# A graph kernel on one core: two nodes or edges in each transpose and product, a bias laid into PSUM beforehand, input loads on two queues

**Profiler page.** The page is one execution under the profiler, slowest core; times in us unless marked ns, Lnnn a source line. Parts: engine busy times, 40 slices in busy tenths (PEclk is TensorE's granted clock), DMA queues, the critical chain, the costliest instruction groups (busy, mean ns, idle before and its releaser), DMA issues. The chain is left out here.

```text
span 2772.5 us, 22941 instructions
## 1 busy us (share of the span) xinstructions
PE 1219.6 (44%) x4597; PEld 819.1 (30%) x4597; DVE 1848.4 (67%) x3677; ACT 857.1 (31%) x1585; POOL 1823.8 (66%) x1607
## 2 busy tenths in 40 slices
PE   4687823544443443443436535433433433433300
PEld 4576711222221221221224413322322322322200
DVE  6868866556466565566576578776776776776663
ACT  1223205555465464565532211111111111111111
POOL 1000037777777777777777177777777777777776
PEclk9555555555555555555556556655656656656555
DMA  2334333434443443444434132221222222221110
GB/s 65 90 105 111 105 77 84 134 103 120 127 116 107 130 116 109 130 116 110 134 85 132 53 127 85 86 79 64 87 76 67 87 76 67 86 76 53 61 46 12
DMA packets 91815, 255.95 MB, mean 92 GB/s; under 512 B 31782, under 2 KB 39047, under 8 KB 91771
## 3 DMA queue, kind: packets, MB, share of 16 engines
q1 hardware_dynamic: 41403, 183.66, 21.3%
q0 software_dynamic: 50368, 71.78, 10.6%
HBM read 157.76 MB, written 102.23 MB: 94 GB/s over the span
## 5 line engine op out<-in xcount | busy, mean ns | idle before, releaser
L572 POOL DMA_INDIRECT area<-rows,gi x1176 | 1349.8, 1148 | 406.3 <-issue 382.9
L620 POOL DMA_INDIRECT out<-area,place x392 | 457.8, 1168 | 119.4 <-issue 119.4
L765 PE MATMUL psR<-area,row_t 128*98 128x512 f16 (+1 forms) x896 | 303.1, 505 | 477.1 <-DVE area L1191 424.4
L670 PE MATMUL psP<-V,vT 65*125 65x40 f32 (+1 forms) x1586 | 322.8, 392 | 103.1 <-ACT vT L831 90.2
L670 PEld LDWEIGHTS psP<-V,vT 65*125 65x125 f32 (+1 forms) x1586 | 315.5, 309 | 122.3 <-ACT vT L831 101.5
L765 PEld LDWEIGHTS psR<-area,row_t 128*98 128x98 f16 x896 | 142.6, 174 | 632.4 <-DVE area L1191 437.4
L748 PE MATMUL psR<-area 128*128 128x392 f16 x392 | 198.8, 507 | 296.3 <-ACT area L872 256.2
L908 ACT ACTIVATE area<-area 128x896 f32<-128x896 f32 x84 | 79.8, 950 | 582.9 <-DVE area L1270 429.7
L1333 DVE TENSOR_TENSOR sc<-area 128x280 f32<-128x280 f32 x28 | 12.7, 455 | 366.2 <-DMA area<-rows,gi 366.1
L895 ACT ACTIVATE ex<-dl 128x28 f32<-128x28 f32 x56 | 12.6, 226 | 758.9 <-DVE dl L1354 758.9
L872 ACT ACTIVATE area<-iota_h,half_hi 128x392 f16<-128x392 f16 x392 | 237.6, 606 | 0.0
(11 more groups left out here) (269 smaller groups left out, 2261.8 us busy)
## 6 DMA issues: line engine op xcount, KB each, us to landing
rows<-area SPq DMA_DIRECT2D x50, 787.5 KB
area<-tail_digits SPq DMA_DIRECT2D x28, 896.0 KB, 4.4
rows<-area SPq DMA_DIRECT2D x28, 735.0 KB, 3.5
area<-rows SPq DMA_DIRECT2D x28, 735.0 KB, 4.1
area<-rows SPq DMA_DIRECT2D x25, 787.5 KB
area<-rows,gi POOLq DMA_INDIRECT x1176
head_xs<-area SPq DMA_DIRECT2D x28, 448.0 KB, 2.5
area<-head_xs SPq DMA_DIRECT2D x28, 448.0 KB, 4.9
```

Source lines behind the costliest of these rows:

```text
L572: pool.indirect_dma_start(out=to[:, b, k, 0:tab.shape[1]], out_offset=None, in_=tab, in_offset=bass.IndirectOffsetOnAxis(ap=gi[:, b, n, k: ...
L620: pool.indirect_dma_start(out=out, out_offset=bass.IndirectOffsetOnAxis(ap=place[:, b, k:k + 1].bitcast(U32), axis=0), in_=rowO[:, b, k, 0 ...
L670: te.matmul(psP[0:parts, k // half, (k % half) * w:(k % half + 1) * w], vT[:, k * P:k * P + parts], V[:, 0:w], start=True, stop=True)
L765: te.matmul(psR[g % 2][0:HH, 0:w], row_t[:, n, c, :], hot_lo[:, c, 4 * g * P:4 * g * P + w], start=c == 0 and n == 0, stop=c == HB - 1 and ...
```

**Old kernel.**

| | before |
|---|---|
| median of 3 runs | 2763.65 us (2762.7 to 2765.12) |
| the profiled execution | 2774.79 us, span 2772.5 us |
| mean granted TensorE clock | 0.566 of full speed |
| VectorE busy | 1848.4 us (67%) |
| GpSimd busy | 1823.8 us (66%) |
| TensorE busy (matmuls / weight loads) | 1219.6 us (44%) / 819.1 us (30%) |
| ScalarE busy | 857.1 us (31%) |
| first gather begins | 387.5 us |
| last gather of hop 1 / first gather of hop 2 | 1535.7 us / 1598.2 us |

**Reference program.**

```python
def _agg(ent, rel, head, tail, etype, fc_w, fc_b):
    a_input = jnp.concatenate([ent[head], ent[tail]], axis=-1)
    e_input = jnp.sum((a_input @ fc_w.T + fc_b) * rel[etype], axis=-1)
    e = jax.nn.leaky_relu(e_input, negative_slope=0.2)
    m = jax.ops.segment_max(e, head, num_segments=n)
    exp_e = jnp.exp(e - m[head])
    denom = jax.ops.segment_sum(exp_e, head, num_segments=n)
    alpha = exp_e / denom[head]
    agg = jax.ops.segment_sum(ent[tail] * alpha[:, None], head, num_segments=n)
    return agg + ent
ent = x
for _ in range(2):
    ent = _agg(ent, relation_emb, head, tail, edge_type, fc_w, fc_b)
    ent = ent / jnp.maximum(jnp.linalg.norm(ent, axis=-1, keepdims=True), 1e-12)
return layernorm(x + ent)
```

**Patch.**

- Transposes take two nodes (or edges) at a time, 128 values instead of 64 or 65, and products multiply them by a V of 128 x 80 with two blocks on its diagonal. There are 8 of each for a node chunk instead of 16, and 7 for an edge chunk instead of 14.
- The bias no longer enters by a row of ones in `vT`: ScalarE copies it into the PSUM banks before each set of products (`bias_in`), and the products add onto it (`start=False`).
- The rows of hop 1 go to a tile `done_x`, from which TensorE reads pairs; ScalarE copies them to `rowO`.
- Heads and types are loaded by one queue, tails and weights by another (issued by ScalarE), each in three pieces (120 partitions, 7 and 1) instead of two (127 and 1). VectorE waits for each as it needs it. ScalarE, not VectorE, copies V.
- Sorted keys are stored and reloaded before the sorted types, and VectorE waits for the types later.
- `NODE_HALVES`, before the 14 turns, goes from 12, 14, 17, 20, 23, 26, 29, 32, 35, 38, 41, 44, 47, 50 to 16, 16, 19, 20, 24, 25, 29, 31, 35, 37, 41, 44, 48, 50.

The core of the diff, with its indentation cut by eight and the declarations of semaphores left out:

```diff
-w_sb = sb("w_sb", [C, 2 * C])
+w_sb = sb("w_sb", [C, 2, 2, C])
-V = sb("V", [CO, 2 * R])
+V = sb("V", [P, 4 * R])
+bias_row = sb("bias_row", [P, 2 * R])
...
-vT = sb("vT", [CO, KN * P])
+done_x = sb("done_x", [P, 2, K, C])
+vT = sb("vT", [P, KN // 2 * P])
...
+def edges_in(eng, a, n, done):
+    for lo, hi in ((0, PS), (PS, full)):
+        eng.dma_start(raw[lo:hi, n, :], a[lo * T:hi * T].rearrange("(p t) -> p t", t=T)).then_inc(done, 16)
+    eng.dma_start(raw[full:P, n, 0:rest], a[full * T:E].rearrange("(p t) -> p t", p=1)).then_inc(done, 16)
 def turns(step):
...
-NODE_HALVES = [min(2 * NCN, 12 + n * 38 // 13) for n in range(14)]
+NODE_HALVES = list(itertools.accumulate((16, 0, 3, 1, 4, 1, 4, 2, 4, 2, 4, 3, 4, 2)))
...
 @block.sync
 def _(sp):
-    for n, a in enumerate((src, dst, etype)):
-        sp.dma_start(raw[0:full, n, :], a[0:full * T].rearrange("(p t) -> p t", t=T)).then_inc(s_load if n else s_src, 16)
-        sp.dma_start(raw[full:P, n, 0:rest], a[full * T:E].rearrange("(p t) -> p t", p=1)).then_inc(s_load if n else s_src, 16)
-    sp.dma_start(w_sb[:, :], fc_w).then_inc(s_load, 16)
-    with nc.allow_non_contiguous_dma(reason="a small transposed weight"):
-        sp.dma_start(relT[:, :], rel.rearrange("r c -> c r")).then_inc(s_load, 16)
-        sp.dma_start(bias_c[:, :], fc_b.rearrange("(c a) -> c a", a=1)).then_inc(s_load, 16)
-    sp.dma_start(sorted_keys[NPAD:NPAD + 1].rearrange("(p t) -> p t", p=1), lastkey[:, :]).then_inc(s_load, 16)
-    sp.dma_start(rows0[N:N + P, :], zeros[:, 0:WE]).then_inc(s_load, 16)
-    sp.dma_start(rows0[N + P:NPAD, :], zeros[0:NPAD - N - P, 0:WE]).then_inc(s_load, 16)
+    edges_in(sp, src, 0, s_src)
+    edges_in(sp, etype, 2, s_typ)
...
+    sp.dma_start(sorted_keys[NPAD:NPAD + 1].rearrange("(p t) -> p t", p=1), lastkey[:, :]).then_inc(s_pad, 16)
+    sp.dma_start(rows0[N:N + P, :], zeros[:, 0:WE]).then_inc(s_pad, 16)
+    sp.dma_start(rows0[N + P:NPAD, :], zeros[0:NPAD - N - P, 0:WE]).then_inc(s_pad, 16)
     def nodes(i, static):
...
-    sp.wait_ge(s_sorted, 2)
-    sp.dma_start(sorted_types.rearrange("(p t) -> p t", t=SF), kinds[0:SP_, :]).then_inc(s_store, 16)
-    sp.wait_ge(s_store, 32)
+    sp.wait_ge(s_store, 16)
+    sp.wait_ge(s_pad, 48)
-    sp.dma_start(type_h[:, :], sorted_types.rearrange("(p t) -> p t", t=T)).then_inc(s_again, 16)
+    sp.wait_ge(s_sorted, 2)
+    sp.dma_start(sorted_types.rearrange("(p t) -> p t", t=SF), kinds[0:SP_, :]).then_inc(s_kstore, 16)
+    sp.wait_ge(s_kstore, 16)
+    sp.dma_start(type_h[:, :], sorted_types.rearrange("(p t) -> p t", t=T)).then_inc(s_kagain, 16)
...
-    sp.wait_ge(s_load, 16 * 10)
...
-    gp.memset(vT[C:CO, :], 1.0).then_inc(s_set, 1)
-    gp.memset(V[C:CO, :], 0.0).then_inc(s_set, 1)
-    pool.wait_ge(s_load, 16 * 10)
+    gp.memset(V[:, :], 0.0).then_inc(s_set, 1)
+    gp.memset(bias_row[:, :], 0.0).then_inc(s_set, 1)
+    pool.wait_ge(s_wts, 16 * 4)
...
-    pool.wait_ge(s_load, 16 * 10)
+    pool.wait_ge(s_pad, 48)
...
     def weights():
-        pe.wait_ge(s_load, 16 * 10)
+        pe.wait_ge(s_wts, 16 * 4)
-        te.matmul(psM[0:C, 0:R], w_sb[:, C:2 * C], relT[:, :], start=True, stop=True).then_inc(s_bc, 1)
-        te.matmul(psM[0:C, R:2 * R], w_sb[:, 0:C], relT[:, :], start=True, stop=True).then_inc(s_bc, 1)
+        for n in range(2):
+            te.matmul(psM[:, n * R:(n + 1) * R], w_sb[:, 1 - n, :, :].rearrange("o n c -> o (n c)"), relT[:, :],
+                      start=True, stop=True).then_inc(s_bc, 1)
+    def open_banks():
+        for n in range(2):
+            te.matmul(psP[:, n, 0:KN // 2 * 2 * R], ones[:, :], zeros[:, 0:KN // 2 * 2 * R], start=True,
+                      stop=True).then_inc(s_v2, 1)
     def transposes(row, n, parts, w, tr):
...
-    def products(n, parts, w, pr):
-        half = -(-n // 2)
+    def products(n, parts, c, pr):
+        w = 2 * R * c // C
-            te.matmul(psP[0:parts, k // half, (k % half) * w:(k % half + 1) * w],
-                             vT[:, k * P:k * P + parts], V[:, 0:w], start=True, stop=True)
+            te.matmul(psP[0:parts, k // KT, (k % KT) * w:(k % KT + 1) * w], vT[0:c, k * P:k * P + parts], V[0:c, 0:w],
+                      start=False, stop=True, skip_group_check=True)
...
-        for t in range(0, KN, KT):
+        for t in range(0, KN // 2, KT):
-                last = te.transpose(psT[0:C, t // KT, (k - t) * P:(k - t) * P + PN], xs[0:PN, j % 2, k, :],
-                                    ident[0:PN, 0:PN])
+                last = te.transpose(psT[:, t // KT, (k - t) * P:(k - t) * P + PN],
+                                    xs[0:PN, j % 2, 2 * k:2 * k + 2, :].rearrange("p k c -> p (k c)"), ident[0:PN, 0:PN])
     def node_products(j):
-        if j > 0:
-            pe.wait_ge(s_nb, j)
-        products(KN, PN, 2 * R, s_npr)
+        pe.wait_ge(s_pre, j + 1)
+        products(KN // 2, PN, 2 * C, s_npr)
     def node_half(n):
...
+    open_banks()
-    pe.wait_ge(s_mat, 1)
+    pe.wait_ge(s_v2, 5)
...
-        pe.wait_ge(s_mat, 1 + n + 1)
+        pe.wait_ge(s_mat, n + 1)
     def project(j, b):
-        transposes(lambda k: rowO[:, b, k, 0:CO], K, P, CO, s_tr)
+        transposes(lambda k: done_x[:, b, 2 * k:2 * k + 2, :].rearrange("p k c -> p (k c)"), G, P, 2 * C, s_tr)
-        if not (isinstance(j, int) and j == 0):
-            pe.wait_ge(s_out, j)
-        products(K, P, 2 * R, s_pr)
+        pe.wait_ge(s_pre, NCN + 1 + j)
+        products(G, P, 2 * C, s_pr)
     def count(j, static, half):
...
     for h in range(2):
-        pe.wait_ge(s_mat, 4 + 3 * h + 1)
+        pe.wait_ge(s_mat, 3 + 3 * h + 1)
-        pe.wait_ge(s_mat, 4 + 3 * h + 2)
+        pe.wait_ge(s_mat, 3 + 3 * h + 2)
-        pe.wait_ge(s_mat, 4 + 3 * h + 3)
+        pe.wait_ge(s_mat, 3 + 3 * h + 3)
-            transposes(lambda k: rowO[:, 0, k, 0:CO], 1, P, CO, s_tr)
+            transposes(lambda k: rowO[:, 0, k, 0:C], 1, P, C, s_tr)
-            pe.wait_ge(s_out, NCH)
-            products(1, P, 2 * R, s_pr)
+            pe.wait_ge(s_pre, NCN + 1 + NCH)
+            products(1, P, C, s_pr)
             def ahead(i, static):
...
 @block.scalar
 def _(act):
+    act.wait_ge(s_clean, 1)
+    edges_in(act, dst, 1, s_dst)
+    for n in range(2):
+        act.dma_start(w_sb[:, :, n, :], fc_w.rearrange("o (h c) -> o h c", h=2)).then_inc(s_wts, 16)
+    with nc.allow_non_contiguous_dma(reason="a small transposed weight"):
+        act.dma_start(relT[:, :], rel.rearrange("r c -> c r")).then_inc(s_wts, 16)
+        act.dma_start(bias_c[:, :], fc_b.rearrange("(c a) -> c a", a=1)).then_inc(s_wts, 16)
+    act.wait_ge(s_set, 9)
+    act.wait_ge(s_bc, 3)
+    sc_.copy(V[0:C, 0:2 * R], psM[0:C, 0:2 * R]).then_inc(s_v2, 1)
+    sc_.copy(V[C:P, 2 * R:4 * R], psM[C:P, 0:2 * R]).then_inc(s_v2, 1)
+    sc_.copy(bias_row[:, R:2 * R], psM[:, 2 * R:3 * R]).then_inc(s_v2, 1)
+    act.wait_ge(s_v2, 5)
+    def bias_in():
+        sc_.copy(psP[:, :, 0:KN // 2 * 2 * R].rearrange("p n (k r) -> p n k r", r=2 * R),
+                 bias_row[:, :].unsqueeze(1).unsqueeze(1).to_broadcast([P, 2, KN // 2, 2 * R])).then_inc(s_pre, 1)
+    bias_in()
     def copies(tr, done, out_sem, n, w, parts, link_sem, rows):
...
-    NB, NBN = -(-K // KT), -(-KN // KT)
+    NB, NBN = -(-G // KT), -(-KN // 2 // KT)
     def node(j):
...
-            o = vT[0:C, t * KT * P:(t + 1) * KT * P].rearrange("p (k q) -> p k q", q=P)[:, :, 0:PN]
-            sc_.copy(o, psT[0:C, t, :].rearrange("p (k q) -> p k q", q=P)[:, :, 0:PN]).then_inc(
+            o = vT[:, t * KT * P:(t + 1) * KT * P].rearrange("p (k q) -> p k q", q=P)[:, :, 0:PN]
+            sc_.copy(o, psT[:, t, :].rearrange("p (k q) -> p k q", q=P)[:, :, 0:PN]).then_inc(
...
+        act.wait_ge(s_nb, j + 1)
+        bias_in()
     def node_square(j, b):
...
-        sc_.copy(rowO[:, b, :, B0:WE].rearrange("p (n k) r -> p n k r", n=2),
-                 psP[:, :, 0:K // 2 * 2 * R].rearrange("p n (k r) -> p n k r", r=2 * R)).then_inc(s_out, 1)
+        for n in range(2):
+            k0, k1 = 2 * KT * n, min(2 * KT * (n + 1), K)
+            last = sc_.copy(rowO[:, b, k0:k1, B0:WE],
+                            psP[:, n, 0:(k1 - k0) * 2 * R].rearrange("p (k r) -> p k r", r=2 * R))
+        last.then_inc(s_out, 1)
+        act.wait_ge(s_out, j + 1)
+        bias_in()
...
-                copies(s_tr, j * NB, s_trc, K, vT, P, s_act, CO)
+                act.wait_ge(s_v, j + 1)
+                if not static:
+                    act.wait_ge(s_dump[b], 16 * i)
+                sc_.copy(rowO[:, b, :, 0:C], done_x[:, b, :, :]).then_inc(s_act, 1)
+                copies(s_tr, j * NB, s_trc, G, vT, P, s_act, 2 * C)
         def pair(i, static, chunk=chunk):
...
-            copies(s_tr, NCH * NB, s_trc, 1, vT, P, s_act, CO)
+            copies(s_tr, NCH * NB, s_trc, 1, vT, P, s_act, C)
...
-    dve.wait_ge(s_src, 32)
-    dve.wait_ge(s_load, 16 * 10)
+    dve.wait_ge(s_src, 48)
     link(ve.tensor_tensor(t_key[:, :], t_src[:, :], heads, ALU.add))
```

(30 more changed lines are left out.)

**Forecast.** GpSimd's gathers were taken to set the pace outside the sort, with gains before the first gather and between the hops. 20 + 47 + 2 + 5 = 74 us, from 2763.65 to about 2690 us, range 2670 to 2710 us.

**Outcome.** Faster: a run takes 3.3% less time than it did.

| | before | after |
|---|---|---|
| median of 8 runs | 2764.39 us (2756.19 to 2767.76) | 2672.62 us (2665.95 to 2678.01) |
| ratio, 95% interval | | 0.9669 (0.9655 to 0.9684) |
| the profiled execution, span | 2774.79, 2772.5 us | 2674.76, 2672.6 us |

A forecast was written before the change was run, and what follows sets the result against it.

The forecast's parts named there:

- Waits at the turns: In the sort, VectorE's 58.8 us of waits at seven turns of the keys fall to some 10: about 47 us gained.
- one price: In the sort, TensorE's products of a node chunk take 6.94 us in a piece, keeping VectorE waiting at the turns.
- Start: Before the first gather, keys begin near 10 us, not 30.57: 20 us gained, and 0.4 us from weight copies leaving VectorE.
- Two queues and in pieces: At the start, heads and tails loaded on two queues and in pieces let the keys begin near 10 us: 20 us.
- Keys ahead of types: After the sort, keys no longer wait for the types' trip through DRAM: about 2 us gained.
- Between the hops: In GpSimd's 52.5 us wait, half of the last chunk's transposes (4.24 us) and products (6.19 us) goes: about 5 us gained.
- Inside hop 1: GpSimd's gathers set the pace, some 41 us a chunk; halving TensorE's work there should be worth almost nothing.
- The other side that was feared: In hop 1, added ScalarE copies and the bias wait cost 3.5 us in 28 chunks, 98 us: 2788 us; slower, chance 0.02.

**Why the prediction was right, and where its steps were off.**

The kernel became 91.8 us faster (2764.39 to 2672.62 us, ratio 0.9669, 0.9655 to 0.9684); 74 us, to 2690 us, within 2670 to 2710 us, were forecast, so the result lies near the lower end of the range. The main cause is the one named: VectorE no longer waits for TensorE at the turns of the keys in the sort, 58.8 us before and 0 after. The second is the earlier start of the sort, 22.8 us. In the two traces all steps together gave 99.9 us, some 8 us of which belong to the two executions that were traced.

1. **Waits at the turns: 47 us forecast, 58.8 us measured.** The mechanism was right, the size low, because 10 us were expected to stay. The forecast credited halved work and new placing together and left their shares open. The runs show that either part alone does most of it. The kernel before with only the new placing waited 18.0 us at the turns and took 2731.42 us, 35 us less than before (ratio 0.9874). The changed kernel with only the placing put back waited 17.1 us and took 2685.83 us, 13 us more than the change (11 us by the ratios to before). So either part removes some 41 of the 58.8 us, and both together all of it. The waits stood at the second of two turns that are only a few sort steps (1 to 7) apart: the old placing put 2 or 3 halves of node chunks into every such gap, the new one puts 0, 1, 1, 2, 2, 3 and 2.

2. **The price of TensorE's work itself was read too simply.** The forecast knew one price, 6.94 us for a chunk's products. That price holds at the lower clock: the trace before shows the same products at 6.94 us (granted clock 0.50) and at 4.50 us (0.80). Halved, they took 3.6 us in every chunk, the lower level throughout. With all transposes and products of the node stage doubled in the changed kernel, TensorE was busy for only 46 us more from 12 to 300 us, where the same amount of work takes 138 us in the changed kernel, the turns waited only 7.3 us, and the kernel took 2677.33 us, 4.7 us more by the medians and not clear of noise by the ratios. Under the denser work the upper level came in for part of the time, and a product's record fell from 420 to 320 ns. The Trainium skill, TensorE: Matmul & The Clock Gate, "The HAM clock gate (the 'warmup' mystery)", says that activity releases a gate between 1.2 and 2.4 GHz; the 5.07 and 3.12 us for 16 records in the doubled kernel, at granted clocks of 0.50 and 1.00, agree.

3. **Start: 20.4 us forecast (20 of them in the sum of 74), 22.8 us measured, and the reason given was half wrong.** "Two queues and in pieces" were held together. With the pieces back at 127 rows and 1, still on two queues, the first sort step began at 32.72 us in place of 12.95 and the kernel took 2691.56 us, 19 us more (17 us by the ratios). With everything on one queue but in pieces of 120, 7 and 1 rows, it began at 12.86 us and the kernel took 2667.75 us. So the second queue gave nothing and the pieces nearly all. VectorE's separate waits have a part that no run isolates: before, it waited for ten transfers together, and in the changed kernel the bias, one of them, was there only when GpSimd copied it at 13.95 us, where VectorE had begun on the keys at 8.28 us. By these two starts a common wait would have cost up to 5.7 us, an estimate. A load of 127 rows of 1568 bytes moved at 24 to 25 GB/s, about 8 us, and two at a time shared that rate; the share of the 16 DMA engines was 0.07 meanwhile, about one of them. With the loads in pieces of 120 rows, edges, weights and nodes together moved at 230 GB/s from 4 to 9 us, with a share of 0.94. The Trainium skill, DMA: Bandwidth & Descriptors, "Why a DMA increments its semaphore by 16 and not by 1", says that a transfer is split over the largest number of engines, up to 16, that divides its outer size, so that 127 partitions go to one engine; the two rates and the two shares agree with that.

4. **Keys ahead of types: 2 us forecast, 2.8 us in the traces** (12.75 to 9.99 us from the last sort step to the first gather). VectorE's wait for the reloaded edges there fell from 5.1 us, for the types, to 2.3 us, for the keys. No run had this part alone.

5. **Between the hops: 5 us forecast, 5.0 us in the traces.** With TensorE's work of hop 1 and the seam doubled, GpSimd's wait there went from 47.5 back to 52.4 us; before it was 52.5 us. This term is shown by the traces (the time, 2671.97 us, differs too little from that of the changed kernel to show it).

6. **Inside hop 1 nothing was forecast, and about 10 us came.** Its 784 gathers took 1149.5 us before and 1144.9 us with the new placing alone; in the changed kernel and the five made from it they took 1131.6 to 1138.9 us. With TensorE's work in hop 1 doubled it was 1135.7 us, so this is not the halved work. Every 112 gathers GpSimd stood idle for 2.0 to 6.6 us, six times in hop 1. These six pauses add up to 26.7 us before and 17.2 us after, 9.5 of the 10.6 us between the two traces; the gathers themselves (885.7 and 884.5 us busy) and the short pauses between them (0.3 us each) are alike. The six add up to 21.6 us with the new placing alone and to 14.8 to 17.8 us in the five kernels made from the changed one. What sets their length no run isolates: each ended 2 to 9 us after a load of node rows was issued, but such a load comes with every chunk, and the pause only with every fourth. The cause stays open; so does its size, since the profiled execution of before was itself 10.4 us above its median.

The other side that was feared, hop 1 made up to 98 us longer by the copies of bias and rows that ScalarE does in addition, did not come: hop 1 got shorter.

**What to carry to other kernels.**

Where a fast engine works through a chain and a second one does side work between its requests, look at how long each gap is before making the side work cheaper: moving pieces of it out of the short gaps took away 41 of 58.8 us of waits here with TensorE's instructions unchanged, as much as halving its work did. Before giving a load a second queue, look at its share of the 16 DMA engines: 127 rows had 0.07, and cutting off 7 of them brought the gain that a second queue did not. A duration of TensorE is a price at one clock level: here halved work ran at the lower level throughout, and doubled work partly at the upper.

**What the runs showed of the hardware.**

**A granted clock of 1.00 need not be the clock that ran.** In the changed kernel the record shows 1.00 until about 1350 us. The line of products within that (matmuls and weight loads, then granted clock, DMA share, GB/s):

```profile
160.00:180.00 20.00, 7.24 (x32) 6.92 (x32) 1.00 0.55 149
```

In the changed kernel with the old placing, the same products at a granted clock of 0.50:

```profile
240.00:260.00 20.00, 7.24 (x32) 6.92 (x32) 0.50 0.31 91
```

The same time for the same work. In the doubled kernel, too, 16 records from 20 to 30 us took the 5.07 us of the lower level under a recorded 1.00. So the value from the start on says nothing until the record's first fall, and the mean clock (0.566 before, 0.805 after) is no gain: executions of the changed kernel with means of 0.571 and 0.803 took 2675.33 and 2671.33 us.

**Beside a fill on GpSimd a small operation of VectorE took seven times as long.** Before, GpSimd set a row of ones in `vT` while VectorE did a small operation on 8 columns:

```profile
7.71 1.80 POOL L563 MEMSET vT<- 1x2048 f32 x1
7.71 1.82 DVE L966 TENSOR_SCALAR bits<-bits 128x8 f32<-128x8 f32 x1
```

After, with that fill gone, the same operation took 0.25 us. In the kernel before with the new placing alone, which keeps the fill, it took 1.82 us again; in the five kernels made from the changed one, 0.18 us. No run changed the fill alone. The 1.6 us are most of the 2.4 us by which the start beat the forecast.
